# In layer 0, m in two halves of the batches, the second half behind the first scores; the bias behind the marks, x loaded in two parts

**Profiler page.** How to read it: one execution, slowest core, us unless ns; L and a number is a source line. 1 busy time by engine, 2 the same in 40 slices (tenths; PEclk the granted TensorE clock), 3 DMA queues, 4 the chain that set the end, 5 groups by cost and what they waited for, 6 DMA issues and landing times.

```text
span 406.9 us, 7412 instructions
## 1 busy us (share of the span) xinstructions
PE 396.3 (97%) x2894; PEld 308.4 (76%) x2894; DVE 337.1 (83%) x460; ACT 252.8 (62%) x430; POOL 232.1 (57%) x228
## 2 busy tenths in 40 slices
...
DMA packets 8683, 12.87 MB, mean 32 GB/s; under 512 B 943, under 2 KB 3452, under 8 KB 8649
## 3 DMA queue, kind: packets, MB, share of 16 engines
...
## 4 chain that ended last, share of the span: by engine, by line
PE 89%; DVE 5%; ACT 4%; issue 1%; DVEq 0%
PE ps L651 20%; PE ps L714 17%; PE ps L665 16%; PE ps L510 9%; PE ps L734 9%; PE ps L619 5%; PE ps L538 3%; PE ps L590 2%; PE ps L683 2%; DVE mx L1006 2%; DVE prob L1017 2%; PE ps L556 1%; ACT pT L834 1%; PE ps L446 1%; PE ps L566 1%
## 5 line engine op out<-in xcount | busy, mean ns | idle before, releaser
L1017 DVE TENSOR_TENSOR prob<-ps,mx 128x539 f32<-128x539 f32 (+2 forms) x128 | 96.3, 795 | 6.4
L1006 DVE TENSOR_REDUCE mx<-ps 128x16 f32<-128x1232 f32 x64 | 92.1, 1439 | 10.2 <-PE ps L619 8.6
L834 ACT COPY pT<-ps 128x512 f32<-128x512 f32 x128 | 68.8, 591 | 46.5 <-PE ps L665 45.0
L1164 POOL TENSOR_TENSOR prob<-prob,rec 128x1024 f32<-128x1024 f32 x48 | 91.9, 1914 | 0.0
L714 PE MATMUL ps<-pT,vw 128*128 128x512 f32 (+1 forms) x160 | 74.9, 596 | 0.8 <-ACT pT L840 0.8
L850 ACT ACTIVATE prob<-prob 128x1232 f32<-128x1232 f32 x48 | 59.2, 1241 | 22.4 <-DVE prob L1017 22.4
L665 PE MATMUL ps<-vectors_sb,prob 128*128 128x128 f32 (+1 forms) x544 | 71.1, 274 | 0.7 <-ACT pT L834 0.6
L665 PEld LDWEIGHTS ps<-vectors_sb,prob 128*128 128x128 f32 (+1 forms) x544 | 60.3, 140 | 9.9 <-issue 6.8
L1162 POOL TENSOR_TENSOR rest<-prob,rec 128x208 f32<-128x208 f32 x48 | 26.6, 554 | 71.8 <-DVE rec L1035 68.3
L1146 POOL TENSOR_TENSOR pairs<-prob 128x608 f32<-128x608 f32 x32 | 41.0, 1281 | 40.4 <-ACT prob L850 23.1
L651 PE MATMUL ps<-m_hi,xT_hi 128*128 128x512 f32 x144 | 57.3, 398 | 1.0 <-DVE prob L1017 1.0
(11 more groups left out here) (128 smaller groups left out, 672.6 us busy)
## 6 DMA issues: line engine op xcount, KB each, us to landing
...
```

Source lines behind the costliest of these rows:

```text
L834: last = nc.scalar.copy(to[:, 4 * i:4 * i + 4], ps[:, bank + i].rearrange("p (c n) -> p c n", n=P))
L1006: nc.vector.tensor_reduce(to, by_heads, AX.X, ALU.max).then_inc(s_max, 1)
L1017: nc.vector.tensor_tensor(by_head(prob[:, t % RING])[:, heads], scores_, mx[:, t % RING, heads].unsqueeze(2).to_broadcast([P, number, KEYS ...
L1164: nc.gpsimd.tensor_tensor(middle, middle, by_two.to_broadcast([P, PAIRS, 2, HALF]), ALU.mult).then_inc(s_prob, 1)
```

**Starting point.**

- median of 3 runs: 408.65 us (408.45 to 408.94)
- the profiled execution: time, span: 408.69 us, 406.9 us
- TensorE (PE) busy: 396.3 us, 97%
- VectorE (DVE) busy: 337.1 us, 83%
- ScalarE (ACT) busy: 252.8 us, 62%
- GpSimd (POOL) busy: 232.1 us, 57%
- chain that ended last: PE 89%, DVE 5%, ACT 4%
- granted TensorE clock: 1.00

**Reference program.**

```python
q = hidden_states @ Wq
k = encoder_hidden_states @ Wk
v = encoder_hidden_states @ Wv
logits = jnp.einsum('bhqd,bhkd->bhqk', q, k) * scale
logits = logits + col_bias[None, None, :, :]   # four token columns, from two masks
probs = jax.nn.softmax(logits, axis=-1)
out = jnp.einsum('bhqk,bhkd->bhqd', probs, v)
out = out.transpose(0, 2, 1, 3).reshape(B, HW, HEADS * HEAD_DIM)
out = out @ Wo + bo
return out + residual
```

**Change tried.** In layer 0 a step of m no longer holds two heads of all four batches, but four heads of two batches: the first four steps fill all heads of the first two batches, the last four the other two. Each step has twelve matmuls of 154 columns in place of six of 308, and two instructions in place of one on ScalarE and on VectorE. The first scores wait for the first four steps (and for the bank that they take over), the scores of tile 8 for the last. The bias for the marked columns is a step of its own that stands behind k0.0. The first batch of x is loaded and awaited by itself; the other three follow between the next weight pieces. Of the four pieces of wk in layer 0, VectorE makes the low part of two and GpSimd that of the others. All four orders are new, in all layers; the heads of them are shown.

```diff
-SPLIT_BY_VECTOR = [(0, "wk", i) for i in range(4)]
+SPLIT_BY_VECTOR = [(0, "wk", i) for i in range(2)]
...
 TENSOR_ORDER = """
-ctx0.0 marks0.0 k0.0 k0.1 k0.2 m0.0 k0.3 m0.1 m0.2 m0.3 m0.4 m0.5 m0.6 m0.7 v0.0 scores0.0 v0.1 scores0.1 v0.2 v0.3
-scores0.2 vw0.0 others0.0 scores0.3 turn0.0 vw0.1 turned0.0 scores0.4 turn0.1 turn0.2 vw0.2 vw0.3 scores0.5 turn0.3
+ctx0.0 marks0.0 k0.0 k0.1 k0.2 k0.3 m0.0 m0.1 m0.2 m0.3 m0.4 m0.5 scores0.0 m0.6 m0.7 scores0.1 v0.0 v0.1 scores0.2
+v0.2 v0.3 scores0.3 turn0.0 vw0.0 vw0.1 scores0.4 turn0.1 turn0.2 vw0.2 others0.0 scores0.5 turn0.3 turned0.0 vw0.3
...
 SCALAR_ORDER = """
-split0.wk0 ctx0.0 split0.wk1 split0.wk2 split0.wk3 split0.wq0 k0.0 x0.0 k0.1 x0.1 k0.2 x0.2 m0.0 split0.wq1 k0.3 m0.1
-m0.2 split0.wv0 m0.3 m0.4 m0.5 m0.6 m0.7 split0.wv1 split0.wv2 v0.0 split0.wv3 v0.1 exp0.0 split1.wk0 x0.3 v0.2 v0.3
+split0.wk0 split0.wk1 ctx0.0 split0.wk2 split0.wk3 k0.0 k0.1 split0.wq0 split0.wq1 k0.2 split0.wv0 k0.3 m0.0 m0.1 x0.0
+m0.2 m0.3 split0.wv1 m0.4 m0.5 x0.1 split0.wv2 split0.wv3 x0.2 x0.3 m0.6 exp0.0 m0.7 v0.0 v0.1 split1.wk0 exp0.1 v0.2
...
 VECTOR_ORDER = """
-split0.wk0 sides0.0 ctx0.0 split0.wk1 split0.wk2 split0.wk3 marks0.0 k0.0 k0.1 k0.2 m0.0 k0.3 m0.1 m0.2 m0.3 m0.4 m0.5
+sides0.0 split0.wk0 ctx0.0 split0.wk1 marks0.0 k0.0 bias0.0 k0.1 k0.2 k0.3 m0.0 m0.1 m0.2 m0.3 m0.4 m0.5 shift0.0 m0.6
...
 GPSIMD_ORDER = """
-split0.wq0 split0.wq1 split0.wv0 x0.0 x0.1 split0.wv1 split0.wv2 split0.wv3 x0.2 half0.0 half0.1 sum0.0 split1.wk0
+scale1.0 split0.wk2 split0.wk3 split0.wq0 split0.wq1 x0.0 split0.wv0 split0.wv1 half0.0 x0.1 x0.2 split0.wv2
...
+        FIRST_M = PAIRS // 2
+
+        def last_m(l, i):
+
+            return FIRST_M + 2 * i + 1 if l == 0 else 4 * i + 3
+
+        def batches_of(c):
+
+            half = 1 - c // FIRST_M
+            return slice(half * BK // 2, (half + 1) * BK // 2), slice(half * BATCH // 2, (half + 1) * BATCH // 2)
+
+        def of_step(tensor, c, u):
+
+            return tensor[:, batches_of(c)[1], 2 * (c % FIRST_M) + u::PAIRS].rearrange("p b i k -> p i b k")
+
+        def in_banks(bank, u):
+
+            return ps[:, bank:bank + 2, u * BK // 2:(u + 1) * BK // 2].rearrange("p i (b k) -> p i b k", k=KEYS)
...
                 if n == WRING - 1:
-                    for b in range(BATCH):
-                        sp.dma_start(xT[:, b], x[b]).then_inc(s_x, 16)
+                    sp.dma_start(xT[:, 0], x[0]).then_inc(s_first_x, 16)
+                elif WRING <= n < WRING + BATCH - 1:
+                    sp.dma_start(xT[:, n - WRING + 1], x[n - WRING + 1]).then_inc(s_x, 16)
...
+            def first_m(l, c):
+                bank = take("m", l, c)
+                n = c % FIRST_M
+                pe.wait_ge(s_dve, BY_DVE["k", l, n, 0])
+                if c < FIRST_M and n % 2 == 0:
+                    wait_split(l, "wq", n // 2)
+                keys = batches_of(c)[0]
+                for u in range(2):
+                    pair = 2 * n + u
+                    q_hi, q_lo = by_pair(w_hi, l, "wq", pair), by_pair(w_lo, l, "wq", pair)
+                    for step, (q, kT) in enumerate(((q_hi, kT_hi), (q_hi, kT_lo), (q_lo, kT_hi))):
+                        for i in range(2):
+                            rows = slice(HDIM * i, HDIM * i + HDIM)
+                            to = ps[:, bank + i, u * BK // 2:(u + 1) * BK // 2]
+                            mm = nc.tensor.matmul(to, q[rows], kT[rows, pair, keys], start=(step == 0), stop=(step == 2))
+                            if u == 1 and step == 2:
+                                mm.then_inc(s_full, 1)
...
                 if t == 0:
+                    pe.wait_ge(s_dve, BY_DVE["m", l, FIRST_M - 1 if l == 0 else PAIRS - 1, 0])
+                if l == 0 and t == 0 and LAST_USE[0] in BY_DVE:
+
+                    pe.wait_ge(s_dve, BY_DVE[LAST_USE[0]])
+                elif l == 0 and t == 0:
+                    pe.wait_ge(s_act, BY_ACT[LAST_USE[0]])
+                elif l == 0 and t == TILES // 2:
                     pe.wait_ge(s_dve, BY_DVE["m", l, PAIRS - 1, 0])
...
             def m(l, c):
                 bank = slot_banks("m", l, c)
                 act.wait_ge(s_full, FULL["m", l, c, 0])
+                if l == 0:
+                    for u in range(2):
+                        last = nc.scalar.copy(of_step(m_hi, c, u), in_banks(bank, u))
+                    last.then_inc(s_act, 1)
+                    return
...
+            def bias_of_tiles(_, n):
                 dve.wait_ge(s_ind, 1)
...
             def m(l, c):
                 bank = slot_banks("m", l, c)
                 dve.wait_ge(s_act, BY_ACT["m", l, c, 0])
+                if l == 0:
+                    for u in range(2):
+                        last = nc.vector.tensor_tensor(of_step(m_lo, c, u), in_banks(bank, u), of_step(m_hi, c, u).bitcast(F32),
+                                                       ALU.subtract)
+                    last.then_inc(s_dve, 1)
+                    return
```

More of the change, by code:

```diff
@@ L116 @@
 TENSOR_ORDER = """
-ctx0.0 marks0.0 k0.0 k0.1 k0.2 m0.0 k0.3 m0.1 m0.2 m0.3 m0.4 m0.5 m0.6 m0.7 v0.0 scores0.0 v0.1 scores0.1 v0.2 v0.3
-scores0.2 vw0.0 others0.0 scores0.3 turn0.0 vw0.1 turned0.0 scores0.4 turn0.1 turn0.2 vw0.2 vw0.3 scores0.5 turn0.3
-v1.0 turn0.4 k1.0 turn0.5 scores0.6 turn0.6 turn0.7 out0.0 scores0.7 out0.1 out0.2 turn0.8 turn0.9 scores0.8 out0.3
-out0.4 out0.5 scores0.9 turn0.10 turn0.11 out0.6 turn0.12 turn0.13 scores0.10 out0.7 turn0.14 turn0.15 scores0.11
-turn0.16 turn0.17 out0.8 out0.9 out0.10 scores0.12 out0.11 out0.12 turn0.18 scores0.13 out0.13 out0.14 turn0.19
@@ L122 @@
[L122 to L141, removed]
@@ L142 @@
-vw3.2 vw3.3 scores3.14 turn3.20 turn3.21 out3.16 turn3.22 turn3.23 scores3.15 turn3.24 rows3.2 out3.17 out3.18 out3.19
-turn3.25 turn3.26 out3.20 out3.21 out3.22 out3.23 turn3.27 turn3.28 out3.24 out3.25 out3.26 out3.27 turn3.29 turn3.30
-out3.28 turn3.31 rows3.3 out3.29 out3.30 out3.31
+ctx0.0 marks0.0 k0.0 k0.1 k0.2 k0.3 m0.0 m0.1 m0.2 m0.3 m0.4 m0.5 scores0.0 m0.6 m0.7 scores0.1 v0.0 v0.1 scores0.2
+v0.2 v0.3 scores0.3 turn0.0 vw0.0 vw0.1 scores0.4 turn0.1 turn0.2 vw0.2 others0.0 scores0.5 turn0.3 turned0.0 vw0.3
@@ new lines @@
+k1.0 scores0.6 turn0.4 v1.0 turn0.5 turn0.6 scores0.7 turn0.7 turn0.8 out0.0 out0.1 out0.2 scores0.8 out0.3 turn0.9
+turn0.10 out0.4 scores0.9 out0.5 turn0.11 out0.6 turn0.12 turn0.13 scores0.10 turn0.14 turn0.15 out0.7 turn0.16
+scores0.11 turn0.17 out0.8 out0.9 out0.10 sums1.0 scores0.12 out0.11 out0.12 out0.13 scores0.13 turn0.18 turn0.19
+out0.14 turn0.20 newx0.0 scores0.14 out0.15 turn0.21 turn0.22 turn0.23 scores0.15 turn0.24 out0.16 out0.17 out0.18
+turn0.25 scores1.0 out0.19 sums1.1 out0.20 scores1.1 turn0.26 turn0.27 out0.21 out0.22 newx0.1 scores1.2 turn0.28
@@ new lines @@
+turn0.29 out0.23 turn0.30 scores1.3 turn0.31 turn1.0 out0.24 out0.25 out0.26 scores1.4 turn1.1 turn1.2 turn1.3 out0.27
+turn1.4 scores1.5 turn1.5 turn1.6 newx0.2 out0.28 out0.29 scores1.6 sums1.2 out0.30 out0.31 scores1.7 turn1.7 turn1.8
+vw1.0 o1.0 o1.1 scores1.8 turn1.9 turn1.10 sums1.3 o1.2 recs1.0 scores1.9 turn1.11 turn1.12 proj1.0 newx0.3 scores1.10
+turn1.13 vw1.1 turn1.14 turn1.15 o1.3 turn1.16 scores1.11 o1.4 o1.5 turn1.17 turn1.18 turn1.19 scores1.12 recs1.1
+turn1.20 turn1.21 turn1.22 scores1.13 turn1.23 vw1.2 o1.6 proj1.1 vw1.3 scores1.14 k2.0 k2.1 scores1.15 turn1.24 k2.2
@@ new lines @@
+k2.3 m2.0 o1.7 m2.1 m2.2 m2.3 m2.4 m2.5 m2.6 o1.8 m2.7 v2.0 scores2.0 turn1.25 turn1.26 v2.1 recs1.2 scores2.1
+turn1.27 turn1.28 v2.2 turn1.29 scores2.2 turn1.30 v2.3 proj1.2 scores2.3 turn1.31 turn2.0 turn2.1 o1.9 o1.10 recs1.3
+scores2.4 turn2.2 vw2.0 vw2.1 o1.11 scores2.5 turn2.3 turn2.4 proj1.3 vw2.2 scores2.6 turn2.5 turn2.6 others2.0 vw2.3
+turn2.7 scores2.7 out2.0 out2.1 out2.2 turn2.8 turn2.9 scores2.8 out2.3 turn2.10 out2.4 scores2.9 turn2.11 turn2.12
+turn2.13 out2.5 out2.6 turned2.0 scores2.10 turn2.14 out2.7 turn2.15 turn2.16 scores2.11 out2.8 out2.9 out2.10 out2.11
@@ new lines @@
+scores2.12 turn2.17 turn2.18 out2.12 out2.13 turn2.19 turn2.20 scores2.13 out2.14 out2.15 turn2.21 turn2.22 turn2.23
+scores2.14 k3.0 k3.1 scores2.15 k3.2 k3.3 out2.16 m3.0 m3.1 out2.17 out2.18 m3.2 m3.3 out2.19 turn2.24 turn2.25
+out2.20 m3.4 m3.5 out2.21 out2.22 m3.6 m3.7 out2.23 turn2.26 scores3.0 turn2.27 turn2.28 v3.0 turn2.29 scores3.1
+turn2.30 v3.1 v3.2 turn2.31 scores3.2 out2.24 out2.25 v3.3 scores3.3 turn3.0 out2.26 out2.27 scores3.4 turn3.1 turn3.2
+others3.0 turn3.3 out2.28 scores3.5 out2.29 out2.30 out2.31 turned3.0 turn3.4 scores3.6 turn3.5 turn3.6 vw3.0 vw3.1
@@ new lines @@
+scores3.7 turn3.7 turn3.8 out3.0 out3.1 scores3.8 turn3.9 rows3.0 out3.2 vw3.2 vw3.3 out3.3 scores3.9 turn3.10
+turn3.11 out3.4 out3.5 out3.6 out3.7 scores3.10 turn3.12 turn3.13 out3.8 out3.9 scores3.11 turn3.14 turn3.15 out3.10
+rows3.1 out3.11 scores3.12 turn3.16 turn3.17 out3.12 turn3.18 turn3.19 scores3.13 out3.13 out3.14 out3.15 scores3.14
```

(77 more changed lines are left out.)

10 lines of the change are left out of this document (7 added, 3 removed).

**After the run.**

| | before | after |
|---|---|---|
| median | 408.54 us (408.28 to 408.94, 6 runs) | 420.9 us (418.17 to 421.51, 6 runs) |
| span of the profiled execution | 406.9 us | 419.4 us |
| its mean granted TensorE clock | 1.000 | 0.984 |

The account below looks back on a forecast made before the run. TensorE was taken to set the pace from the first scores on. Products put off cost 3.45 us, less 1.8 us for earlier scores and 0.8 us for closing waits: 0.85 us slower, 409.5 us, range 407.0 to 411.4 us.

Parts of the forecast that it names:

- a spread that could not be summed from rows: Layers 1 to 3: the new orders add a spread, given no size of its own.
- The first scores 1.8 us earlier: Layer 0 start: three evictions of m fewer give 2.3 us, halved copies take back about 0.5 us.
- The price of a halved copy: ScalarE's evictions of m: 616 columns take 0.62 us, two of 308 take 0.73 us; five steps give back about 0.5 us.
- The second scores as much earlier as the first: Layer 0 start: second scores move up with the first, some 1.8 us, VectorE's shift lying between them as before.
- Work put off is paid in full: v0.0 and v0.1 (3.45 us) now follow the second scores, where TensorE is full: 3.45 - 1.8 = 1.65 us lost.
- the 0.8 us taken off again: Later waits, such as 1.07 us behind ScalarE's copies at 54.78 us, should partly close with v0.0 and v0.1 as filler.
- The forecast of 0.85 us: Whole kernel: 0.85 us slower, 409.5 us; slower given 0.41, within 0.2% 0.27, faster 0.32.

**Why the prediction was wrong.**

**The main cause.** The change made the kernel 12.4 us slower, and about half of it, 5.4 to 6.1 us, comes from one copy of 0.36 us in layer 1 that the new ScalarE order puts off: turn1.15, a copy of turned probabilities, now stands behind two exps (exp1.9 and exp1.10, 2.66 us) and the widening of the inverse sums (wide1.1, 0.60 us). With turn1.15 moved back ahead of exp1.9 in the changed kernel it took 414.8 us in place of 420.9; with the same copy put behind exp1.9 and wide1.1 in the kernel before (and the step sums1.3, which needs its bank, behind it) it took 413.23 us in place of 409.3. In the changed kernel TensorE waits 3.83 us for the copy, then runs some microseconds at half clock, and the next tile falls 6.05 us further behind. With the new orders behind the old start the loss is 8.5 us; m in halves is no part of that.

**The step that failed: only the start was summed.** The prediction worked out the start of layer 0 and left the new orders of layers 1 to 3 as a spread that could not be summed from rows, with a range up to 411.4 us. They cost 8.5 us by themselves. The largest part of it can be read from the full order tables and priced from the trace of before: there o1.3, the product that needs the copy, started at 156.68 us and wide1.1 ended at 159.47 us, so a copy behind wide1.1 comes about 3 us late. The old kernel with that copy moved showed a wait of 3.06 us.

**The first scores 1.8 us earlier.** They came 0.95 us earlier. The prediction counted eight evictions of m (VectorE writing the low part out of PSUM) against five and took the seven in 5.45 us as their pace. But the first of the eight had been done at 15.12 us, in the shadow of k0.3, and in the new order all of m stands behind k0.3: the evictions start at 17.36 us against 17.22 us for the seven, so two are saved and not three. The fifth ended at 22.04 us, where the last had ended at 22.67 us, 0.63 us earlier: the five took 4.7 us with their waits for ScalarE's halved copies, 0.94 us each in place of 0.78. The other 0.3 us come from a step that the prediction passed over. Before, TensorE was still at v0.0 when the eighth eviction ended, and the first scores followed it without a wait; the row of the chain of before is

```profile
21.10 1.98 PE ps L510 x12
```

The price of a halved copy was right: two of 308 columns took 0.74 us on ScalarE, one of 616 had taken 0.62.

**The second scores as much earlier as the first.** The prediction took VectorE's shift to lie between them "as before". The second scores started at 27.91 us, 0.43 us later than before, as the first took 3.11 us and not 1.72. And the second shift was 1.76 us later, because VectorE's order has m0.7 ahead of it, and ScalarE copied m0.7 only behind the first exp (28.68 to 29.91 us). With work in TensorE's wait ahead of the first scores these took 1.75 us; with that copy ahead of exp as well the second tile was another 1.05 us earlier.

**Work put off is paid in full: this held, the 0.8 us taken off again did not.** The prediction said that TensorE sets the pace, so that v.0 and v.1, moved behind the second scores, cost their own 3.45 us less what the scores are earlier, and it took 0.8 us off again for waits that would close. With the new start and the old order behind it (413.47 us) the tiles were 4.7 us later from the fifth on, 4.70 still in layer 3, at full clock. So nothing closed. By the trace the changed kernel is 3.63 us later at the end of layer 0. With eight matmuls in the wait ahead of the first scores, which kept the clock up, it was 2.08 us; the new orders behind the old start gave 0.74 us there. The forecast of 0.85 us, with 0.8 us of closing waits in it, was too low.

**The clock.** The prediction had it nowhere, since the rows of before show 1.00 all through.
**What stays open.** With the copy of layer 1 put back, the copy of m0.7 ahead of exp and work in the wait ahead of the first scores, all in one kernel, it took 413.01 us, still 3.7 us more than before. Its tiles are 2.30 us later at the end of layer 0, 4.92 at the end of layer 1 and 5.50 at the start of layer 3. In layer 1 its loss grows by 1.2 us at tile 8 and again at tile 14. All five traces with the new orders show both steps, and ahead of them TensorE waits 0.84 and 1.09 us for ScalarE's copies of vw; in layer 1 the trace of before has no wait of TensorE above 0.51 us. That these waits are the cause is argued; putting the copies back was not tried. In the changed kernel the chain of waits has a load of weights of 4.79 us ahead of layer 3, which the chain of before has not:

```profile
284.17 3.44 PE ps L533 x24
...
287.63 4.79 DMA w_sb<-in_w
...
292.44 0.62 ACT w_hi L819
```

That this load costs the 2.0 us that are lost between the last tile of layer 2 and the first of layer 3 is not shown: TensorE worked on through it and stood only 0.92 us behind it, and in two runs with the same order whose chains lack the load (the copy of layer 1 put back; the new orders behind the old start) 1.1 us were lost there all the same. Nor were x in two parts and the place of the bias tried by themselves.
